# Two int32/float32 staging paths become casting DMAs on the GpSimd queue

**Profiler page.** How to read it: one execution, slowest core, us unless ns; L and a number is a source line. 1 busy time by engine, 2 the same in 40 slices (tenths; PEclk the granted TensorE clock), 3 DMA queues, 4 the chain that set the end, 5 groups by cost and what they waited for, 6 DMA issues and landing times.

```text
span 9142.3 us, 85407 instructions; the slowest of 8 cores (9106.5 to 9142.3 us)
## 1 busy us (share of the span) xinstructions
PE 8105.2 (89%) x36280; PEld 3606.6 (39%) x36280; DVE 1611.0 (18%) x2340; ACT 1262.5 (14%) x1500; POOL 566.1 (6%) x1076
## 2 busy tenths in 40 slices
PE   4399999998355799999995799999996899999998
PEld 1144444443111344444443344444442344444444
DVE  3211111111322211111111211111113211111111
ACT  0511010113011110110104210110122210010111
POOL 0000000000000000000000000000000000000000
PEclk6599999999677899999996899999998999999998
DMA  9134434433333334434442244334442343444433
GB/s 299 55 148 151 157 148 151 157 150 113 110 146 148 134 147 153 156 144 155 154 151 101 109 149 161 146 145 156 151 142 85 120 157 148 152 157 146 153 150 135
DMA packets 201977, 1323.83 MB, mean 145 GB/s; under 512 B 23169, under 2 KB 23298, under 8 KB 97026
## 3 DMA queue, kind: packets, MB, share of 16 engines
q0 software_dynamic: 154368, 1082.20, 32.3%
q10 hardware_dynamic: 27648, 134.23, 4.0%
q1 hardware_dynamic: 19586, 101.94, 3.5%
HBM read 726.88 MB, written 50.33 MB: 85 GB/s over the span
## 4 chain that ended last, share of the span: by engine, by line
PE 85%; DMA 6%; DVE 5%; ACT 3%; issue 1%; ACTq 0%; DVEq 0%; SPq 0%
PE PB L593 26%; PE PB L508 26%; PE PB L514 26%; PE PB L703 4%; DMA ABUF<-wa 3%; DMA MI<-mask 2%; DVE WTM L662 2%; DVE XN L453 1%; ACT L354 1%; PE PB L291 1%; PE PB L748 1%; DVE XN L449 0%; DVE GS L446 0%; ACT L772 0%; ACT L316 0%
## 5 line engine op out<-in xcount | busy, mean ns | idle before, releaser
L508 PE MATMUL PB<-XN,GBUF 128*128 128x512 bf16 x11008 | 2440.8, 380 | 84.2 <-DVE XN L453 84.2
L514 PE MATMUL PB<-XN,UBUF 128*128 128x512 bf16 x11008 | 2432.0, 379 | 0.0
L593 PE MATMUL PB<-H,DBUF 128*128 128x512 bf16 x11008 | 2394.6, 380 | 24.1 <-DVE H L552 24.1
L508 PEld LDWEIGHTS PB<-XN,GBUF 128*128 128x128 bf16 x11008 | 1078.9, 98 | 1394.9 <-issue 102.1
L593 PEld LDWEIGHTS PB<-H,DBUF 128*128 128x128 bf16 x11008 | 1073.1, 98 | 1342.5 <-issue 63.9
L514 PEld LDWEIGHTS PB<-XN,UBUF 128*128 128x128 bf16 x11008 | 1077.1, 98 | 1298.7
L538 ACT ACT_TABLE_LOAD x344 | 441.4, 1283 | 5810.9 <-DVE GS L530 5810.9
L703 PE MATMUL PB<-XN,WTM 128*128 128x512 bf16 x2048 | 561.9, 440 | 462.4 <-DVE WTM L662 403.3
L605 DVE SCALAR_TENSOR_TENSOR R<-PB,SDV,R 128x512 f32<-128x512 f32 x384 | 288.2, 750 | 2147.1 <-PE PB L593 2140.8
L545 DVE SCALAR_TENSOR_TENSOR US<-PB,SUV,RB 128x512 f32<-128x512 f32 x344 | 258.3, 751 | 2093.2 <-PE PB L514 2093.2
L530 DVE SCALAR_TENSOR_TENSOR GS<-PB,SGV,RB 128x512 f32<-128x512 f32 x344 | 258.1, 750 | 1865.2 <-PE PB L508 1865.2
(11 more groups left out here) (51 smaller groups left out, 1217.6 us busy)
## 6 DMA issues: line engine op xcount, KB each, us to landing
GBUF<-wg POOLq DMA_DIRECT2D x344, 1024.0 KB, 5.6
UBUF<-wu POOLq DMA_DIRECT2D x344, 1024.0 KB, 7.6
DBUF<-wd POOLq DMA_DIRECT2D x256, 928.0 KB, 4.8
DBUF<-wd POOLq DMA_DIRECT2D x128, 896.0 KB, 4.7
MI<-mask ACTq DMA_DIRECT2D x32, 1024.0 KB, 11.1
MI<-mask SPq DMA_DIRECT2D x32, 1024.0 KB, 11.2
ABUF<-wa SPq DMA_DIRECT2D x32, 1024.0 KB
wtmc<-WTM ACTq DMA_DIRECT2D x64, 512.0 KB, 4.8
```

What stands on the lines that cost most here:

```text
L508: ins = t.matmul(PB[0 + 2 * par][:], GB[par][:, dk * 128:(dk + 1) * 128], XN[:, dk * TH:(dk + 1) * TH], start=(dk == 0), stop=(dk == NDK - 1))
L514: ins = t.matmul(PB[1 + 2 * par][:], UB[par][:, dk * 128:(dk + 1) * 128], XN[:, dk * TH:(dk + 1) * TH], start=(dk == 0), stop=(dk == NDK - 1))
L593: ins = t.matmul(PB[4 + bpar][:], DB[spar][:, ik * 128:(ik + 1) * 128], H[:, ik * TH:(ik + 1) * TH], start=(ik == 0), stop=(ik == nik - 1))
```

**Starting point.**

| | us |
|---|---|
| two timed runs | 9151.30 and 10006.36 (median 9578.83) |
| the profiled execution, its own time | 9144.11 |
| its span, slowest core (core 1) | 9142.3 |
| spans of the 8 cores | 9106.5 to 9142.3 |
| TensorE busy, matmul | 8105.2 (89% of the span) |
| VectorE / ScalarE / GpSimd busy | 1611.0 / 1262.5 / 566.1 |
| mask slices, from first to last | about 12 to 225 |
| masked linear layer, first half | about 2327 to 3041 |
| masked linear layer, second half | about 6990 to 7242 |

**Task.**

```python
def ffn(x):                       # int8 weights, 11008 inner
    h = silu(x @ (w_gate*s_gate).T) * (x @ (w_up*s_up).T)
    return h @ (w_down*s_down).T
def attn(x):                      # weight f32 (4096, 4096), mask int32 (4096, 4096)
    bm = mask.reshape(128, 32, 128, 32).sum(axis=(1, 3)) > 0
    w  = (weight.reshape(128, 32, 128, 32) * bm[:, None, :, None]).reshape(4096, 4096)
    return x @ w.T + bias
x = x + 0.5 * ffn(layernorm(x))
x = x + attn(layernorm(x))
x = x + 0.5 * ffn(layernorm(x))
```

**Patch.** The mask slices are loaded by the GpSimd queue straight into four bf16 buffers; the int32 buffers and the VectorE casts are gone, and a buffer is free again when the matmuls that read it are done. In the first half, the f32 weight slices are likewise loaded by the GpSimd queue into bf16 buffers, now three in turn where there were two, with one semaphore each. They were issued from SyncE (even slices) and ScalarE (odd slices); ScalarE keeps the write to `wtmc`. The first three loads wait for the last down-projection matmuls of the feed-forward block. The second half is as it was.

```diff
-    MI0..MI3 = sb(..., [128, 2048], I32, ...)
-    MB16A = sb("MB16A", [128, 2048], BF16, 186080)
-    MB16B = sb("MB16B", [128, 2048], BF16, 190176)
+    MB16A = sb("MB16A", [128, 2048], BF16, 161504)
+    MB16B = sb("MB16B", [128, 2048], BF16, 165600)
+    MB16C = sb("MB16C", [128, 2048], BF16, 169696)
+    MB16D = sb("MB16D", [128, 2048], BF16, 173792)
-    ABUF0 = sb("ABUF0", [128, 16 * 128], F32, 161504)
-    ABUF1 = sb("ABUF1", [128, 16 * 128], F32, 169696)
-    ABUF2 = sb("ABUF2", [128, 16 * 128], F32, 153312)
+    ABUF0 = sb("ABUF0", [128, 16 * 128], BF16, 161504)
+    ABUF1 = sb("ABUF1", [128, 16 * 128], BF16, 165600)
+    ABUF2 = sb("ABUF2", [128, 16 * 128], BF16, 169696)
...
-            psem = (sem_d[0], sem_d[1], sem_a[0], sem_a[1])[par]
-            pq = block.sync if par < 2 else block.scalar
+            psem = psems[par]        # sem_g[0], sem_g[1], sem_n[0], sem_n[1]
...
-                    eng.wait_ge(sem_v.h, cmark[rh - 4])
-                psem.inc(eng.dma_start(MIB[par][:], mask[...]), 16)
-            pq(pdma)
+                    gp.wait_ge(sem_t.h, tmark_prep[rh - 4])
+                psem.inc(gp.dma_start(MB16[par][:], mask[...]), 16)
+            block.gpsimd(pdma)
...
-            def pcast(v, rh=rh, par=par, dneed=dneed, psem=psem):
-                v.wait_ge(psem.h, dneed)
-                if rh >= 2:
-                    v.wait_ge(sem_t.h, tmark_prep[rh - 2])
-                sem_v.inc(v.tensor_copy(MB16[par % 2][:], MIB[par][:]))
-                cmark[rh] = sem_v.n
-            block.vector(pcast)
...
-                    par = sl % 2
+                    par = sl % 3
-                    qsem = sem_d[0] if sl % 2 == 0 else sem_a[1]
-                    qblk = block.sync if sl % 2 == 0 else block.scalar
+                    qsem = (sem_n[0], sem_n[1], sem_n[2])[par] if hf == 0 else \
+                        (sem_d[0] if sl % 2 == 0 else sem_a[1])
+                    qblk = block.gpsimd if hf == 0 else \
+                        (block.sync if sl % 2 == 0 else block.scalar)
...
-                            if sl < 2:
-                                eng.wait_ge(sem_t.h, t_gu1)
+                            if sl < 3:
+                                eng.wait_ge(sem_t.h, mk[("t_d", hf, 1, 93 + par)])
                             else:
-                                eng.wait_ge(sem_v.h, mk[("v_msk", hf, sl - 2)])
+                                eng.wait_ge(sem_v.h, mk[("v_msk", hf, sl - 3)])
```

More of the change, by code:

```diff
@@ L116, in build_nc @@
     DB = [DBUF0, DBUF1, DBUF2]
-    MIB = [MI0, MI1, MI2, MI3]
-    MB16 = [MB16A, MB16B]
+    MB16 = [MB16A, MB16B, MB16C, MB16D]
     AB = [ABUF0, ABUF1, ABUF2]
@@ L153, in build_nc @@
         block.vector(init_v)
-        cmark = {}
         tmark_prep = {}
+        psems = (sem_g[0], sem_g[1], sem_n[0], sem_n[1])
         for rh in range(64):
@@ L159, in build_nc, with pdma, pmm @@
             par = rh % 4
-            psem = (sem_d[0], sem_d[1], sem_a[0], sem_a[1])[par]
-            pq = block.sync if par < 2 else block.scalar
-            def pdma(eng, rh=rh, rt=rt, ch=ch, par=par, psem=psem):
+            psem = psems[par]
+            def pdma(gp, rh=rh, rt=rt, ch=ch, par=par, psem=psem):
                 if rh < 4:
-                    eng.wait_ge(sem_d[0].h, d_init)
+                    gp.wait_ge(sem_d[0].h, d_init)
                 else:
-                    eng.wait_ge(sem_v.h, cmark[rh - 4])
-                psem.inc(eng.dma_start(
-                    MIB[par][:],
+                    gp.wait_ge(sem_t.h, tmark_prep[rh - 4])
+                psem.inc(gp.dma_start(
+                    MB16[par][:],
                     mask[rt * 128:(rt + 1) * 128, ch * 2048:(ch + 1) * 2048]), 16)
-            pq(pdma)
+            block.gpsimd(pdma)
             dneed = psem.n
-            def pcast(v, rh=rh, par=par, dneed=dneed, psem=psem):
-                v.wait_ge(psem.h, dneed)
-                if rh >= 2:
-                    v.wait_ge(sem_t.h, tmark_prep[rh - 2])
-                sem_v.inc(v.tensor_copy(MB16[par % 2][:], MIB[par][:]))
-                cmark[rh] = sem_v.n
-            block.vector(pcast)
-            vneed = sem_v.n
-            def pmm(t, rh=rh, rt=rt, ch=ch, par=par, vneed=vneed):
-                t.wait_ge(sem_v.h, vneed)
+            def pmm(t, rh=rh, rt=rt, ch=ch, par=par, dneed=dneed, psem=psem):
+                t.wait_ge(psem.h, dneed)
                 ins = None
@@ L189, in pmm @@
                                    INDR[:, rt * 128:(rt + 1) * 128],
-                                   MB16[par % 2][:, c4 * 512:(c4 + 1) * 512],
+                                   MB16[par][:, c4 * 512:(c4 + 1) * 512],
                                    start=(rt == 0), stop=(rt == 31))
```

**Estimate beforehand.** It took a serial loop of 10.9 us per pair, just above DMA's 9.9, to bound the first half's linear layer, and DMA the mask stretch; 9144 - 345 - 5 = 8794, about 8800 us, range 8680 to 8920.

**Effect.** The kernel now needs 3.5% less time.

The changed kernel is faster: the ratio of its time to that of the kernel before is 0.9652, 95% interval 0.9635 to 0.9669. The executions compared take 8832.36 to 8836.20 us for it and 9144.11 to 9162.35 us for the kernel before.

What follows compares the result with a forecast made beforehand.

Steps and rivals of the forecast that it cites:

- this order: First half's masked linear layer: odd slice's load stands on ScalarE behind the previous slice's write; VectorE waits about 11 us per pair.
- a gain of 345 us in the linear layer: First half's masked linear layer: falls from 714 us to 368 us, so 345 us are saved.
- 5 in the mask stretch: Mask stretch, 213 us: bytes read stay, bytes written halve; between 0 and 60 us saved, likeliest 5.
- the time of a pair of slices: First half's masked linear layer: 11 to 12 us per pair without the wait, 32 x 11.5 = 368 us.
- The loop itself: Serial loop per pair, first half's linear layer: masking 2.5, two matmul groups of 3.61, addition 0.75, gaps 0.4: 10.9 us.
- collisions: First half's linear layer: some, with moments of low clock, lift a pair from 10.9 us to 11 to 12 us.
- moments of low clock: First half's linear layer: with some collisions, they lift a pair from 10.9 us to 11 to 12 us.
- The 9.9 us that it gave the DMA of a pair: First half's linear layer: 2 MB read and 1 MB written at 315 GB/s take 9.9 us, just under the loop.
- three buffers let loads start a slice earlier: First half's linear layer: three weight buffers let loads start a slice earlier; no separate size given.
- the limit of the mask stretch: Mask stretch: bound by DMA, busy for 0.96 of its 213 us; VectorE's casts were hidden.
- The way to no gain: Casting queue reads 4-byte sources at half rate: mask slice 6.6 us, weight slice about 8 us, kernel about 9155 us.

**Why the prediction had the cause right and made the linear layer 35 us too short.**

**The main cause.** In the kernel before, ScalarE issued the odd weight slices, and each load stood in its program behind the write of the slice before. That write waits for the masking of that slice, so the load left when VectorE already wanted it, and its landing of 9.5 us in the median was open in each of the 32 pairs (VectorE idle 327.5 us for it). With the load moved ahead of the write in ScalarE's program, and nothing else changed, the kernel took 8849.34 and 8869.26 us where the one before took 9142.26; with both loads issued from SyncE, in f32 and with two buffers as before, 8826.70 and 8829.42. The whole change takes 8832.36 to 8836.20. The Trainium skill ("DMA: Bandwidth & Descriptors", "Anatomy of one DMA") says that DMA engines do not wait on semaphores, and that such a wait takes place in the issuing sequencer, ahead of dispatch; the trace agrees, with the load issued 0.43 us after the write that held it (2604.07 and 2603.64). The same page ("Rules for kernel authors") advises to issue a DMA early and to wait for it late; the run with the load moved forward shows what that is worth here, 273 to 293 us.

**The direction and the size.** The prediction named this order, a gain of 345 us in the linear layer and 5 in the mask stretch, and 8800 us in sum, with 8680 to 8920 as its range. The executions compared took 8832.36 to 8836.20 us, inside the range; the layer gave 311 us and the mask stretch nothing (213 us both times). So the sum was short by 34 us in the layer and by 5 in the mask stretch.

**The step that failed: the time of a pair of slices, and the end of the stage.** The prediction took 11 to 12 us for a pair, 32 x 11.5 = 368 us for the stage; the stage took 403 us. Two things were mis-sized.

The larger one is the low clock. The loop itself was right: masking, two groups of matmuls and the addition were put at 10.9 us, and a pair at full clock takes 10.66. But the prediction allowed only 0.6 us a pair above that, for collisions and "moments of low clock", some 19 us in all, and low clock alone cost 49 us. TensorE stands idle for 3.06 us in nearly every pair, and in 22 of the 32 pairs the 32 matmuls take 8.4 to 10.0 us instead of 7.07. Timeline of TensorE in the changed kernel, and two windows (columns: stretch, length, busy us of PE, PEld, DVE, ACT, POOL, granted clock, DMA share, GB/s):

```profile
2537.83 7.07 PE L692 MATMUL PB<-XN,WTM 128*128 128x512 bf16 x32 [3.06 <-DVE WTM L651]
...
2584.95 9.98 PE L692 MATMUL PB<-XN,WTM 128*128 128x512 bf16 x32 [3.06 <-DVE WTM L651]
```

```profile
2534.42:2545.08 10.66, 7.60 (x36) 3.15 (x34) 5.56 (x10) 2.43 (x3) 1.05 (x2) 1.00 0.88 180
...
2582.00:2596.00 14.00, 10.50 (x34) 3.80 (x34) 6.00 (x11) 2.43 (x3) 1.05 (x2) 0.76 0.74 169
```

So TensorE runs such a group partly at 2.4 GHz and partly at 1.2. It is busy for 292 us in the stage; 32 pairs at full clock would be 32 x 7.6 = 243, so low clock costs 49 us. In the second half, where TensorE is busy for 242 of 251 us, the same number of matmuls runs at 0.99: the low clock goes with the idle time of this loop.

The other thing is the end of the stage. After the last addition (2717.9) the statistics go on to 2731, about 13 us which a sum of pairs does not contain. The sum is then 32 x 10.66 = 341, plus 49, plus 13: 403 us.

**Collisions of DMA.** The prediction counted on some as part of the allowance over 10.9 us. None cost time: in the changed kernel no masking waits for a weight slice. The 9.9 us that it gave the DMA of a pair were near. The transfers only become a limit when the loop is opened: with the addition put one tile later the kernel took 8754.54 us, at a DMA share of 0.98 and 9.72 us a pair.

**The third buffer.** The prediction said that three buffers let loads start a slice earlier, and left open what that is worth. It is worth almost nothing: the changed kernel with two of them took 8840.16 us. In the old order a third buffer does save about 100 us (9044.88 us), since the odd load then lands in 6.3 us instead of 9.5, but that gain is not there once the order is right.

**The cast in the DMA.** The prediction took the bytes read for the limit of the mask stretch and expected 5 us of its casts' removal. The stretch took 213 us both ways: the casts had been hidden behind the DMA. The way to no gain that it named, a casting queue that reads 4-byte sources at half the rate, did not occur: a mask slice took 3.3 us both ways. Neither the cast nor GpSimd's queue was needed for the gain: plain f32 loads, all issued from SyncE, gave it.

**What to carry to other kernels.**

When a load lands just as it is wanted, in every round, look at what stands ahead of it in the program of the engine that issues it, before adding buffers or shrinking bytes: a load behind a write that waits for the present tile is never a prefetch, whatever the number of buffers. When a wait has been removed, work out the next loop from the rows and price the low clock that its idle time brings; here that cost 49 us on 341. Then look at what holds that loop: opening it gave a further 78 us. A chain of waits can name a transfer that merely ran beside the real releaser: the changed kernel's chain puts 30% of this stage on the write to DRAM, while the waits show the addition held by TensorE for 212.5 us.

**What the runs showed of the hardware.**

In these runs the cast on the way saved no DMA time, though it halves the bytes that are written. Queue rows (packets, MB, share of 16 engines) of the mask stretch, first before and then after the change:

```profile
q1 hardware_dynamic: 4608, 33.56, 48.7%
q10 hardware_dynamic: 4608, 33.56, 47.3%
```

```profile
q0 software_dynamic: 9216, 33.56, 100.3%
```

Half the bytes written take about the same time of the engines (96.0% and 100.3% of 213 us), 315 GB/s of source both ways (158 written after the cast is about 315 read). In the linear layer the plain f32 loads kept the 16 engines busy for 48.0% of 404 us for 62 slices, 3.1 us each; the casting ones for 54.6% of 403 us for 61 slices and a few other loads of 3 MB, about 3.5 us each. So a slice that is cast on GpSimd's queue was about a tenth dearer than a plain one. It costs nothing in this stage because the engines had time left.

Which engine issues a load made hardly a difference of its own: once the loads leave in time, a pair of slices takes 12.11 us with SyncE alone, 12.10 with SyncE and ScalarE, and 12.19 with GpSimd. The Trainium skill ("DMA: Bandwidth & Descriptors", "Issuing engines are not separate DMA queues") says that all of them end on the same 16 DMA engines, and that several issuers only save issue time; by that rule the even and the odd load gain nothing from separate issuers, and the runs agree.

The granted clock of a window is not always the speed of the matmuls. In the mask stretch it went from 0.68 to 0.95, yet the same 256 matmuls were busy for 103.51 us before and 118.49 after. Timelines of TensorE in that stretch, before and then after (start, us, operation):

```profile
111.62 1.02 PE L188 MATMUL PALL<-MB16B,INDR 128*128 128x512 bf16 x4 [1.40 <-DVE MB16B L178]
```

```profile
111.08 1.87 PE L175 MATMUL PALL<-MB16A,INDR 128*128 128x512 bf16 x4 [1.34 <-DMA MB16A<-mask]
```

After the change, groups of four take 1.87 us where the window of 30 to 200 us shows a clock of 1.00; before, some took 1.02. Why the two disagree there is open. It costs nothing, because DMA ends that stretch; but for the linear layer the reading above rests on the lengths of the matmuls, and not on the clock column alone.
